# Keys and values in a stage of their own, kept in DRAM; cross-attention over duos and quads of head pairs

## The diff under test

A new stage, `keys_and_values`, runs ahead of everything but the set-up. For both layers and all 32 sequences it projects keys and values, splits the keys into three bf16 parts (the parts are subtracted in PSUM by matmuls with a negated identity) and stores parts and values in DRAM; its loops are unrolled. `cross_attention` loads stacks, values and queries from DRAM. Its unit is a duo of pairs: one reduction takes the maxima of two banks, six fills of three banks feed the exps, the shift row is copied by ScalarE, and the value products run for a quad of pairs, half of the chunks per slot. The sums over a quad are stored as they are and put in order by the loads of `project_and_route`. Queries are stored as three parts, and no longer expanded by GpSimd or ScalarE. In the diff below lines taken out are left away, since they stand above.

```diff
...
-def store_queries(e, stored, t, qx_dram, qx):
...
+def store_queries(e, stored, t, q_dram, parts):
+
+    for a, part in enumerate(parts):
+        e.dma_start(q_dram[a][:, bass.ds(t * GROUP, GROUP)], part[:, :]).then_inc(stored, 16)
...
+def keys_and_values(nc, bank, name, k_drams, v_drams, consts, I):
+    LAYERS = 2
+    STEPS = LAYERS * SEQS * KBANKS
+    RING, CTX = 4, 3
+    with Stage(nc, name) as g:
+        wk, wv, bk = [[g.sb(f"{n}{i}", [D, cols]) for i in range(LAYERS)] for n, cols in (("wk", D), ("wv", D), ("bk", 1))]
+        ctx = [g.sb(f"ctx{i}", [D, KEYS]) for i in range(CTX)]
+        kp = [g.sb(f"kparts{i}", [D, PARTS, KEYS], BF16) for i in range(2)]
+        vt = [g.sb(f"values{i}", [D, CHUNKS * D]) for i in range(2)]
+        negb = consts["negb"]
+        S = {n: g.sem(n) for n in ("weights_loaded", "rows_set", "k_ps", "k_high", "rest1_ps", "k_mid", "rest2_ps", "k_low", "v_ps", "v_copied")}
+        ctx_loaded = [g.sem(f"ctx_loaded{i}") for i in range(CTX)]
+        k_stored, v_stored = [g.sem(f"k_stored{i}") for i in range(2)], [g.sem(f"v_stored{i}") for i in range(2)]
+        def layer(m):
+            return m // (SEQS * KBANKS)
+        def part(m, a):
+            n = m % KBANKS
+            return kp[m // KBANKS % 2][:, a, n * KB:(n + 1) * KB]
+        def keys_matmul(e, m):
+            seq, n = m // KBANKS, m % KBANKS
+            if n == 0:
+                e.wait_ge(ctx_loaded[seq % CTX], (seq // CTX + 1) * 16)
+            if m >= RING:
+                e.wait_ge(S["k_low"], m - RING + 1)
+            e.matmul(bank[m % RING][:, 0:KB], wk[layer(m)][:, :], ctx[seq % CTX][:, n * KB:(n + 1) * KB],
+                     start=True, stop=False, skip_group_check=True).then_inc(S["k_ps"], 1)
+        def rest_matmul(e, m, a, before, done, last):
+            e.wait_ge(S[before], m + 1)
+            e.matmul(bank[m % RING][:, 0:KB], negb[:, :], part(m, a),
+                     start=False, stop=last, skip_group_check=True).then_inc(S[done], 1)
+        def values_matmul(e, m):
+            seq, n = m // KBANKS, m % KBANKS
+            if m >= RING:
+                e.wait_ge(S["v_copied"], m - RING + 1)
+            for c in range(CB):
+                lo = (n * CB + c) * CH
+                x = e.matmul(bank[RING + m % RING][0:CH, c * D:(c + 1) * D], ctx[seq % CTX][:, lo:lo + CH], wv[layer(m)][:, :], start=True, stop=True)
+            x.then_inc(S["v_ps"], 1)
+        with nc.Block() as block:
+            @block.sync
+            def _(e):
+                for i in range(LAYERS):
+                    W = f"L{i}_xattn_"
+                    load_all(e, S["weights_loaded"], [(wk[i][:, :], I[W + "WkT"]), (wv[i][:, :], I[W + "WvT"]), (bk[i][:, :], column(I[W + "bk"]))])
+                def load(seq):
+                    if seq >= CTX:
+                        hold(e, S["k_ps"], (seq - CTX + 1) * KBANKS)
+                        hold(e, S["v_ps"], (seq - CTX + 1) * KBANKS)
+                    e.dma_start(ctx[seq % CTX][:, :], I["ctxT"][seq % SEQS]).then_inc(ctx_loaded[seq % CTX], 16)
+                for seq in range(CTX):
+                    load(seq)
+                for seq in range(LAYERS * SEQS):
+                    hold(e, S["k_low"], (seq + 1) * KBANKS)
+                    for j in range(PAIRS):
+                        e.dma_start(k_drams[seq // SEQS][seq % SEQS, j // 4].rearrange("(a r) (j n) -> j r a n", a=PARTS, j=4)[j % 4],
+                                    kp[seq % 2][j * PR:(j + 1) * PR, :, :]).then_inc(k_stored[seq % 2], 16)
+                    hold(e, S["v_copied"], (seq + 1) * KBANKS)
+                    e.dma_start(v_drams[seq // SEQS][seq % SEQS], vt[seq % 2][:, :]).then_inc(v_stored[seq % 2], 16)
+                    if seq + CTX < LAYERS * SEQS:
+                        load(seq + CTX)
+                for b in range(2):
+                    hold(e, k_stored[b], LAYERS * SEQS // 2 * 16 * PAIRS)
+                    hold(e, v_stored[b], LAYERS * SEQS // 2 * 16)
+            @block.tensor
+            def _(e):
+                e.wait_ge(S["weights_loaded"], 48 * LAYERS)
+                for m in range(STEPS + 2):
+                    if m < STEPS:
+                        keys_matmul(e, m)
+                    if 0 <= m - 1 < STEPS:
+                        rest_matmul(e, m - 1, 0, "k_high", "rest1_ps", False)
+                    if 0 <= m - 2 < STEPS:
+                        rest_matmul(e, m - 2, 1, "k_mid", "rest2_ps", True)
+                    if m < STEPS:
+                        values_matmul(e, m)
+            @block.scalar
+            def _(e):
+                e.wait_ge(S["weights_loaded"], 48 * LAYERS)
+                for m in range(STEPS + 1):
+                    if m < STEPS:
+                        e.wait_ge(S["rest1_ps"], m + 1)
+                        e.activation(part(m, 1), bank[m % RING][:, 0:KB], ACT.Identity, bias=bk[layer(m)][:, :]).then_inc(S["k_mid"], 1)
+                    if m >= 1:
+                        e.wait_ge(S["rest2_ps"], m)
+                        e.activation(part(m - 1, 2), bank[(m - 1) % RING][:, 0:KB], ACT.Identity, bias=bk[layer(m - 1)][:, :]).then_inc(S["k_low"], 1)
+            @block.vector
+            def _(e):
+                for i in range(2):
+                    e.memset(vt[i][96:D, :], 0.0).then_inc(S["rows_set"], 1)
+                e.wait_ge(S["weights_loaded"], 48 * LAYERS)
+                e.wait_ge(S["rows_set"], 2)
+                for m in range(STEPS):
+                    seq, n = m // KBANKS, m % KBANKS
+                    if n == 0 and seq >= 2:
+                        e.wait_ge(k_stored[seq % 2], seq // 2 * 16 * PAIRS)
+                        e.wait_ge(v_stored[seq % 2], seq // 2 * 16)
+                    e.wait_ge(S["k_ps"], m + 1)
+                    e.tensor_scalar(part(m, 0), bank[m % RING][:, 0:KB], bk[layer(m)][:, :], None, ALU.add).then_inc(S["k_high"], 1)
+                    e.wait_ge(S["v_ps"], m + 1)
+                    e.tensor_copy(vt[seq % 2][0:CH, n * CB * D:(n + 1) * CB * D], bank[RING + m % RING][0:CH, :]).then_inc(S["v_copied"], 1)
...
+def cross_attention(nc, banks, bank, name, k_dram, values_dram, q_dram, mask_rows, pv_dram, consts, I):
+    QUAD = PAIRS // 2
+    DUOS = SEQS * PAIRS // 2
+    UT = 2 * PAIRS // 2
     TURNS = SEQS // 2
     Q = 2 * SEQ
+    FILLS = 2 * KBANKS
+    SCORES, PV = 4, 7
+    SHIFT = SCORES + 2
+    PROBS = 2 * QUAD
+    HALF = CHUNKS // 2
+    S_LAG, PV_LAG, COPY_LAG = 2, 4, 6
     with Stage(nc, name) as g:
         ks = [g.sb(f"kstack{i}", [STACK, PAIRS, KEYS], BF16) for i in range(2)]
         qs = [g.sb(f"qstack{i}", [STACK, PAIRS, Q], BF16) for i in range(2)]
+        vl = [g.sb(f"vload{i}", [D, CHUNKS * D]) for i in range(2)]
         vs = [g.sb(f"v{i}", [CH, CHUNKS, PAIRS, 2 * PR]) for i in range(2)]
+        pt = [g.sb(f"probs{i}", [CH, CHUNKS, Q]) for i in range(PROBS)]
+        mx3 = [g.sb(f"mx3_{i}", [Q, 2, KBANKS]) for i in range(2)]
+        nmx = [g.sb(f"nmx{i}", [Q, 2, D], BF16) for i in range(2)]
+        pv = [g.sb(f"pv{i}", [D, Q]) for i in range(2)]
+        identb = consts["identb"]
+        S = {n: g.sem(n) for n in ("tiles_set", "queries_set", "max_ps", "bank_max", "duo_max", "shift_ps", "shift_row",
+                                   "score_ps", "probs", "v_ready", "pv_ps", "pv_copied")}
+        k_loaded = [[g.sem(f"k_loaded{i}_quad{r}") for r in range(2)] for i in range(2)]
+        q_loaded, v_loaded = [g.sem(f"q_loaded{i}") for i in range(2)], [g.sem(f"v_loaded{i}") for i in range(2)]
+        pv_stored = [g.sem(f"key_rows_loaded_pv_stored{i}") for i in range(2)]
+        K_DMAS = 16 * len(K_SECTIONS)
+        Q_DMAS = 16 * (2 * PROD + 1 + (mask_rows is not None))
+        def duo(i, w, lag):
+            d = i * UT + w - lag
+            there = not isinstance(i, int) or 0 <= d < DUOS
+            return there, d, (w - lag) % UT // 4, (w - lag) % 4
         def turns(e, slot):
             for w in range(UT):
+                slot(e, 0, w)
+            with e.Fori(1, TURNS) as i:
                 for w in range(UT):
+                    slot(e, i, w)
+            for w in range(COPY_LAG):
+                slot(e, TURNS, w)
+        def maxima(e, s, w, b, dj, k):
+            n = s * KBANKS + k
+            if not (isinstance(s, int) and n < 2):
+                e.wait_ge(S["bank_max"], n - 1)
+            for j in range(2):
+                m = e.matmul(bank[(w + k) % 2 * 2 + j][0:Q, 0:KB], qs[b][:, 2 * dj + j, :], ks[b][:, 2 * dj + j, k * KB:(k + 1) * KB],
+                             start=True, stop=True)
+            m.then_inc(S["max_ps"], 1)
+        def scores(e, d, b, dj, f):
+            n = d * FILLS + f
+            if not (isinstance(d, int) and n < 3):
+                e.wait_ge(S["probs"], n - 2)
+            if f == 0:
+                e.wait_ge(S["shift_row"], d + 1)
+            j, k = 2 * dj + f % 2, f // 2
+            for c in range(k * CB, (k + 1) * CB):
```

(227 more changed lines are left out.)

304 lines of the change are left out of this document (31 added, 273 removed).

## The program it belongs to

```python
q = (query @ Wq + bq).reshape(B, 56, 16, 8)        # 16 heads of 8
k = (ctx @ Wk + bk).reshape(B, 1500, 16, 8)
v = (ctx @ Wv + bv).reshape(B, 1500, 16, 8)
p = softmax(q . k / sqrt(8) over the 1500 keys)
out = (p . v).reshape(B, 56, 128) @ Wo + bo
```

## Baseline

| What | Value |
|---|---|
| profiled execution: its own time, span | 3139.71 us, 3137.9 us |
| busy PE, DVE, ACT, POOL over the span | 75%, 65%, 47%, 38% |
| 420 to 1020 us (layer 0 cross-attention): PE busy, DVE, ACT | 593.33, 480.37, 420.31 of 600 us |
| the same stretch: granted clock, DMA share, GB/s | 1.00, 0.67, 130 |
| 2040 to 2780 us (layer 1 cross-attention): PE busy, granted clock | 731.99 of 740 us, 1.00 |
| 0 to 250 us (self-attention): granted clock | 0.66, then 0.52 |
| POOL products that expand the queries in self-attention (L205) | 20.2 + 13.3 + 6.9 us |
| chain that ended last | issue 1%; the rest of it falls on short pieces of the last stage |

### One profiled run, no edit

One profiled execution on the slowest core, in us unless ns is written; L12 is line 12 of the kernel. 1 busy time (PEld: TensorE's weight loads), 2 busy tenths in 40 slices (PEclk: granted clock), 3 DMA queues, 4 the chain that ended last, 5 costly groups with the idle time before them and its releaser, 6 DMA issues. The chain is left out here.

```text
span 3137.9 us, 77517 instructions
## 1 busy us (share of the span) xinstructions
PE 2367.7 (75%) x25656; PEld 1625.7 (52%) x25656; DVE 2032.7 (65%) x4037; ACT 1468.6 (47%) x3034; POOL 1194.6 (38%) x1028
## 2 busy tenths in 40 slices
PE   1101499999999993499525772599999999993995
PEld 0100277777777772255213552277777777772453
DVE  6886287878887786544592221388878778884344
ACT  0000177677776762144212224276677777761342
POOL 3566244444444420299304441244444444420000
PEclk7555599999999996699756665599999999995998
DMA  0010566666666651477210003566666666653112
GB/s 22 18 35 11 119 120 132 130 130 128 133 130 126 129 106 54 107 173 175 60 47 23 18 12 89 116 130 136 127 128 130 130 131 132 131 93 91 57 57 65
DMA packets 238357, 304.48 MB, mean 97 GB/s; under 512 B 107103, under 2 KB 174735, under 8 KB 238271
## 3 DMA queue, kind: packets, MB, share of 16 engines
q1 hardware_dynamic: 238279, 303.50, 45.9%
HBM read 127.79 MB, written 28.17 MB: 50 GB/s over the span
## 5 line engine op out<-in xcount | busy, mean ns | idle before, releaser
L710 DVE TENSOR_REDUCE xa_mx<-bank 112x1 f32<-112x500 f32 x1536 | 1010.3, 676 | 298.6 <-PE bank L594 276.5
L659 ACT ACTIVATE xa_probs<-bank 125x448 f32<-125x448 f32 x1536 | 815.7, 544 | 183.0 <-PE bank L555 170.6
L555 PEld LDWEIGHTS bank<-xa_qstack,xa_kstack 98*125 98x125 bf16 x6144 | 579.5, 138 | 256.1 <-issue 117.7
L555 PE MATMUL bank<-xa_qstack,xa_kstack 98*125 98x112 bf16 x6144 | 600.0, 220 | 19.9 <-DVE xa_qstack L703 11.4
L594 PE MATMUL bank<-xa_kstack,xa_qstack 98*112 98x500 bf16 x1536 | 609.2, 398 | 4.6 <-issue 4.6
L724 POOL TENSOR_TENSOR xa_krest<-xa_kf,xa_kparts 128x500 f32<-128x500 f32 x186 | 211.6, 1138 | 906.3 <-DVE xa_kparts L699 872.9
L564 PE MATMUL bank<-xa_probs,xa_v 125*32 125x112 f32 x12288 | 400.6, 263 | 1.1 <-ACT xa_pv L664 1.1
L1191 DVE TENSOR_TENSOR ex_weighted<-ex_relu,ex_cB 128x448 f32<-128x448 f32 x264 | 177.1, 671 | 253.4 <-ACT ex_relu L1183 230.8
L539 PE MATMUL bank<-xa_ctx,xa_wk 128*128 128x500 f32 x384 | 208.3, 625 | 118.5 <-DMA xa_kstack<-in_key_rows 100.6
L564 PEld LDWEIGHTS bank<-xa_probs,xa_v 125*32 125x32 f32 x12288 | 277.0, 109 | 32.7 <-ACT xa_probs L659 1.6
L1183 ACT ACTIVATE ex_relu<-bank,ex_b 128x448 f32<-128x448 f32 x264 | 167.7, 635 | 262.5 <-PE bank L1169 262.4
(11 more groups left out here) (223 smaller groups left out, 2899.6 us busy)
## 6 DMA issues: line engine op xcount, KB each, us to landing
xa_kstack<-xa_kparts SPq DMA_DIRECT2D x1024, 140.6 KB, 4.1
xa_ctx<-in_ctxT SPq DMA_DIRECT2D x64, 750.0 KB, 4.3
ex_cB<-expert_weights SPq DMA_DIRECT2D x68, 448.0 KB, 5.6
xa_qstack<-query_operands SPq DMA_DIRECT2D x64, 168.0 KB
ex_cB<-expert_weights SPq DMA_DIRECT2D x8, 896.0 KB, 4.4
query_operands<-sa_qx SPq DMA_DIRECT2D x64, 84.0 KB
query_operands<-pr_qx SPq DMA_DIRECT2D x64, 84.0 KB
ex_wu<-in_up SPq DMA_DIRECT2D x66, 64.0 KB, 1.8
```

Source lines behind the costliest of these rows:

```text
L555: m = e.matmul(bank[SCORES + k][0:CH, c * Q:(c + 1) * Q], ks[b][:, j, lo:lo + CH], qs[b][:, j, :], start=True, stop=True)
L659: e.activation(pt[j % 2][k][:, :, :], bank[SCORES + k][0:CH, 0:CB * Q].rearrange("p (c q) -> p c q", c=CB), ACT.Exp).then_inc(S["probs"], 1)
L710: e.tensor_reduce(mx3[w % 2][:, k:k + 1], bank[k][0:Q, 0:KB], AX, ALU.max).then_inc(S["bank_max"], 1)
```

## Expected

Cross-attention before was taken as bound by TensorE, after by a loop of two engines. 3131.6 - 350 (cross-attention) - 85 (starts, query expansion) + 625 (new stage) = about 3320 us; predicted 3315 us, 8 times in 10 between 3120 and 3470.

## Timing with the edit

Change in run time: +14.1%.

The kernel takes 3576.23 us (median of 4 runs, 3562.94 to 3578.34) against 3132.79 us (4 runs, 3129.97 to 3137.14): ratio 1.1405, 95% interval 1.1374 to 1.1436. It is 14% slower. The profiled execution took 3562.94 us, its span is 3561.2 us.

The account below looks back on a forecast made before the run.

Parts of the forecast that it names:

- Cross-attention: Cross-attention: bound by TensorE before, then a TensorE-ScalarE loop; 5.0 us a duo against 6.4, giving back 350 us in two layers.
- Shorter starts and no query expansion: Stage starts and query expansion: shorter starts and the expansion that falls away give perhaps 85 us more.
- The prediction's remark: Cross-attention before: projections, 0.85 us each on TensorE, are over a quarter of a pair's 3.19 us slot.
- The new stage: Keys and values stage: 9.5 us for each of 64 sequences, or 610 us, and 15 us to fill and drain.
- the better of two rates: New stage's transfers, 2.7 MB a sequence: 167 GB/s per 0.55 share, 8.9 us; the other, 194 per 0.92, 12.8 us.
- The rival, transfers at their own rate: New stage, from the three-tile test: 205 GB/s stays, 13.2 us a sequence, 856 us; no chance given.
- The way to the faster side: Stores near 7 us a sequence, stage 460 us; duo 4.3 us, cross-attention gives back 540; about 2970 us; faster 0.15.

## Review

### Why the prediction was wrong

**The main cause.** The kernel became slower by 423 us of span because making keys and values in a stage of their own took 856 us, while all other stages together gave back only 433. The 856 us divide, by runs: 442 us are left with nearly all stores, and VectorE's waits for them, left out, when TensorE is the bound (busy 396.41 of 410 us); of the other 414 us, 173 went with a third tile for parts and values, 87 more when a fourth tile for context was added to it, and 154 stayed, with the DMA engines 0.96 busy. The 173 us are shown to be a chain of waits, the 87 us a context load that is issued behind the key stores; that the 154 us are the transfers' own time rests on the share alone.

**Cross-attention: the mechanism right, the number in part by luck.** Forecast was that TensorE had been the bound, and that a duo of pairs would then run in a loop of TensorE and ScalarE through the shift row, 5.0 us, giving back 350 us in two layers. The loop is in the trace step by step, 4.72 us a slot; a wait of 1.4 us per sequence (four slots) for queries, which was not foreseen, makes it 5.1 us on average. From the first exp to the last the two layers gave back 149 + 156 = 305 us. That the stages gave back 172 + 178 = 350 us is owed to their starts, from the first transfer to the first exp, which became 21 and 19 us shorter, and to some 5 us at their ends.

**Shorter starts and no query expansion: more than forecast.** 85 us were forecast for both, without a working. Self-attention and the projection ahead of layer 1, where the query expansion fell away, gave back 45 + 40 us by themselves, and the 40 us of the starts came on top, inside the cross-attention stages. So the sum of these two terms, 435 us forecast and 433 measured, holds because 45 us too many in one and as many too few in the other cancel. The prediction's remark that projections are over a quarter of a slot holds for a slot that has one; with six of them to eight slots it is a fifth (6 x 0.85 of 8 x 3.19 us). No term of its sum hangs on that.

**The new stage: the term that failed.** It was put at 9.5 us a sequence, 625 us in all: a little above the largest of three parts (transfers 8.9 us at the better of two rates, issue 8.4 us, TensorE 6.4 us), so the parts were taken to overlap, and no reason was given. It took 13.2 us a sequence and 856 us in all, and that alone moves the sum from 3320 to 3551 us. Two of the parts were sized well: TensorE took 6.4 us a sequence with nearly all stores left out (three steps of 2.13 us), and with more tiles the whole stage ran at 9.3 us a sequence (596.1 / 64), just under the forecast. Issue was put too high: it came to 6.4 us (411.59 to 417.99 in the round of the trace), since a store held the queue 0.62 us and not the 0.94 us of the transfers that it was read from. That the worse of the two rates would have given 12.8 us, close to what was measured, is chance: the same bytes later moved in 9.3 us. What was missed is an order. The low part of a sequence's last step stands behind the first step of the next sequence in the programs of TensorE and of ScalarE; that first step needs a tile which the stores of the sequence before the two must have left; and the stores of the sequence whose tail it is need that low part. So issue (5.1 us), landing (5.3 us) and steps (2.8 us) follow one another, although there are two tiles. Two runs show it. A third tile for parts and values, with the same bytes, took the stage from 856 to 683 us. And putting VectorE's wait for the values' store behind its first key part, with two tiles and the same bytes, took it to 715 us.

The Trainium skill's page "Trainium Kernel Development and Optimization", in its Best Practices, advises double-buffering so that DMA overlaps compute. Here two buffers did not bring that overlap, 13.4 us a sequence over the whole stage (855.9 / 64) against 10.7 (683.4 / 64) with three; the measurement decides, and what matters is when the buffer is asked for again.

**The rival, transfers at their own rate: only a part.** That the 205 GB/s of the stage is all these rows allow fell with the third tile (260 GB/s) and the fourth context tile (299 GB/s). The Trainium skill's page "DMA: Bandwidth & Descriptors", in its Bandwidth section, puts what one core gets from HBM at about 358 GB/s when both cores of a pair stream. The 299 GB/s, over 560 us, stay below it, but windows of two microseconds reach it (361 GB/s from 418.90 to 421.00 us of the traced execution), so no run here shows it as a limit.

**The way to the faster side: not open.** It supposed stores at TensorE's pace, so a stage of 460 us, and a duo at TensorE's 4.3 us. Neither held: the stage came under 460 us, to 442, only with nearly all stores left out, and a duo took 5.1 us on average. With the stores left out the kernel took 3167.88 us against 3137.66 us for the kernel before on the same chip. Some 21 us of the difference are a slowdown of layer 1's cross-attention that this kernel alone has; without it the 442 us still stand against 433 us given back by every saving together. TensorE's work was moved, not removed, and it grew: the split of the keys, which VectorE and GpSimd did before, takes TensorE 0.42 us of each of 192 steps, 81 us of the 442. The traffic to DRAM and back came on top.

### What to carry to other kernels

When work leaves a stage that TensorE bounds for a stage of its own, count it there first at full price, with any work that the engine newly takes over (81 of 442 us here); the rest of the gain has to pay for every byte that now goes to DRAM and back. For a stage with stores, draw the ring of waits: if the tail of one item is issued behind the head of the next, and the head waits for a buffer, two buffers act like one, and the price is the sum of the parts (13.2 us here) instead of the largest. The sign here was a DMA share that swings within a round (0.79 while stores are issued, 0.98 while they land, 0.30 during the steps) beside a compute engine held by a store.

### What the runs showed of the hardware that was not expected

The busy share of the DMA engines is not a fixed fraction of one rate. The same transfers ran at 205 GB/s with a share of 0.76, at 260 with 0.89 after a third tile, and at 299 with 0.96 after a fourth context tile, which is 270, 292 and 311 GB/s for a full share. So a floor worked out from the first kernel (a share of 0.74 of a 13.2 us round, 9.8 us a sequence) was beaten by the last, 9.3 us.

TensorE's granted clock fell within these short waits. In the round of the trace TensorE stood still for 3.9 us; the clock shows 1.00 from 418.90 to 421.00 us, 0.80 to 422.80, and 0.50, the lower of the levels of 1.2 and 2.4 GHz, from the restart at 422.86 to 428.50 us. The value products of a step stood 1.71 us from the next step's start there (423.67 to 425.38 us), against 0.88 us before the wait (417.08 to 417.96 us). Over the stage the clock was 0.79, and 0.98 with nearly all stores left out. Little of this lies in the chain of waits: its one piece of TensorE, from the subtraction's start to ScalarE's, took 0.64 us (422.86 to 423.50) against 0.41 us before the wait (416.66 to 417.07), 0.2 us of a 13.2 us round.
